# A selective-scan layer and a 4-bit FFN on 8 cores: prefix blocks of 512 and 1024 tokens, drives in PSUM, GpSimd drives and halved products, convolution taps after the first projection, FFN in four single tiles

**Profiler page.** One profiled execution on the slowest core, in us unless ns is written; L12 is line 12 of the kernel. 1 busy time (PEld: TensorE's weight loads), 2 busy tenths in 40 slices (PEclk: granted clock), 3 DMA queues, 4 the chain that ended last, 5 costly groups with the idle time before them and its releaser, 6 DMA issues. The chain is left out here.

```text
span 249.8 us, 1803 instructions; the slowest of 8 cores (239.1 to 249.8 us)
## 1 busy us (share of the span) xinstructions
PE 187.2 (75%) x426; PEld 65.4 (26%) x426; DVE 221.1 (89%) x400; ACT 129.6 (52%) x212; POOL 132.7 (53%) x75
## 2 busy tenths in 40 slices
PE   5598795779865993792967695797687676998872
PEld 1242341112311240210113121222122121534451
DVE  0499969999999999969996999999999998596993
ACT  2216399996799947699858542442352300003110
POOL 2000579889989898099955336436535533120112
PEclk9689998897989996667565668566857566788886
DMA  4930000000000000000000000000000000000001
GB/s 60 299 113 0 0 0 1 1 3 0 0 0 0 1 1 0 0 0 0 0 1 3 0 0 1 0 0 0 0 0 0 0 0 0 3 1 0 0 11 32
DMA packets 2682, 3.31 MB, mean 13 GB/s; under 512 B 240, under 2 KB 1904, under 8 KB 2672
## 3 DMA queue, kind: packets, MB, share of 16 engines
q1 hardware_dynamic: 2672, 3.20, 4.7%
HBM read 2.94 MB, written 0.26 MB: 13 GB/s over the span
## 5 line engine op out<-in xcount | busy, mean ns | idle before, releaser
L1039 POOL TENSOR_TENSOR weight<-weight,u 128x1024 f32<-128x1024 f32 x33 | 78.7, 2417 | 16.6 <-ACT weight L642 16.4
L642 ACT ACTIVATE weight<-lag,a_neg 128x512 f32<-128x512 f32 x96 | 60.9, 711 | 10.1 <-DVE lag L818 8.8
L879 DVE TENSOR_TENSOR_SCAN h<-weight,h,seg_drive 128x512 f32<-128x512 f32 x32 | 57.6, 1842 | 0.0
L499 PE MATMUL k_bank<-prod,packed 128*128 128x512 f32 x64 | 47.8, 891 | 10.8 <-POOL prod L1051 10.7
L1051 POOL TENSOR_TENSOR prod<-h,c_row 128x1024 f32<-128x1024 f32 (+1 forms) x15 | 34.9, 2330 | 39.1 <-DVE h L879 36.7
L846 DVE SCALAR_TENSOR_TENSOR weight<-weight,b_bank 128x512 f32<-128x512 f32 x66 | 42.2, 682 | 6.0 <-POOL weight L1039 6.0
L420 PE MATMUL b_bank<-bc_parts,pick_row 96*128 96x512 bf16 x48 | 17.1, 429 | 22.2 <-DVE weight L846 20.0
L694 ACT COPY c_row<-b_bank 128x512 f32<-128x512 f32 x16 | 9.4, 585 | 38.2 <-POOL prod L1051 36.9
L360 PE MATMUL k_bank<-pre_t,w_conv 128*128 128x512 f32 x48 | 24.6, 661 | 4.1 <-DVE w_conv L960 4.1
L391 PE MATMUL k_bank<-xc,packed 128*32 128x512 f32 x40 | 25.5, 772 | 1.6 <-ACT bc_parts L611 1.6
L1032 POOL TENSOR_TENSOR u<-dt,xc 128x1024 f32<-128x1024 f32 x4 | 12.1, 3021 | 25.4 <-DVE dt L806 24.6
(11 more groups left out here) (116 smaller groups left out, 219.9 us busy)
## 6 DMA issues: line engine op xcount, KB each, us to landing
gate<-in_w_ffn SPq DMA_DIRECT2D x1, 560.0 KB, 7.7
taps_bc<-in_taps SPq DMA_DIRECT2D x2, 256.0 KB, 7.2
pre_t<-in_x_pre SPq DMA_DIRECT2D x1, 512.0 KB, 8.0
pre_t<-in_x_pre SPq DMA_DIRECT2D x1, 257.5 KB, 6.7
seg_t<-in_x_seg SPq DMA_DIRECT2D x1, 257.5 KB, 8.2
x_res<-in_x_rows SPq DMA_DIRECT2D x1, 256.0 KB, 8.4
packed<-in_pack SPq DMA_DIRECT2D x1, 133.5 KB, 6.6
w_in<-in_w_in SPq DMA_DIRECT2D x2, 64.0 KB, 4.3
```

Of the source, the lines that this page charges most:

```text
L499: mm(y_bank[half][:, :], ident, prod[:, s % N_PROD, half], start=False, stop=s == NS - 1).then_inc(summed, 1)
L642: last = fn(weight[:, g % N_WEIGHT, half, 0:LEN[c]], lag[:, half, OFF[c]:OFF[c] + LEN[c]], ACT.Exp, scale=a_neg[:, half, s:s + 1])
L879: last = V.tensor_tensor_scan(h[:, s % N_H, half], weight[:, g % N_WEIGHT, half, :], seg_drive[:, s % N_DRIVE, half], h0[:, half, s:s + 1] ...
L1039: G.tensor_tensor(w, w, u[:, c % 2, :, 0:LEN[c]], ALU.mult).then_inc(z_weighted, 1)
```

**Timings so far.**

- time, median of 3 runs: 250.39 us (249.16 to 251.21)
- profiled execution, span of the slowest core (core 5): 249.8 us
- spans of all 8 cores: 239.1 to 249.8 us
- busy: VectorE / TensorE / GpSimd / ScalarE: 221.1 / 187.2 / 132.7 / 129.6 us
- 0 to 30 us: VectorE busy: 19.60 us
- 30 to 152 us: VectorE / GpSimd busy: 114.07 / 94.38 us
- 152 to 205 us: VectorE / TensorE / GpSimd busy, granted clock: 53.00 / 40.68 / 25.90 us, 0.67
- 205 to 250 us: VectorE / TensorE busy: 34.42 / 33.38 us

**Computes.**

```python
xz = x @ W_in;  x_branch, z = split(xz)                  # 128 -> 2 x 256 channels
xc = silu(causal_conv4(x_branch) + conv_b)               # depthwise, 4 taps
B, C, dt = xc @ W_x                                      # 16, 16 and 1 columns
dt = softplus(dt + dt_bias);  A = -exp(A_log)
h[t] = h[t-1] * exp(dt[t] * A) + dt[t] * xc[t] * B[t]    # 256 channels x 16 states, along time
y = ((h . C) + xc * D) * silu(z)
x1 = layernorm(x + y @ W_out)
gate, up = fp4(x1) @ fp4(w_gate).T, fp4(x1) @ fp4(w_up).T
out = layernorm(x1 + fp4(silu(gate) * up) @ fp4(w_down).T)
# fp4: blocks of 16, scale = max|block| / 6, round to 0 .5 1 1.5 2 3 4 6
```

**Patch.** The prefix becomes one block of 512 and one of 1024 tokens. The drives of VectorE's segment states go to PSUM in halves; GpSimd makes the drives of four states itself in SBUF (their weights then lie in PSUM) and its products by C in halves. The running sum is a scan with max and add whose first operand is a zero bank in PSUM. For the first block W_in is applied first and the taps to its product. The 4-bit rounding uses ScalarE's absolute value and two fused steps; it starts from x minus its mean, and the deviation goes into the scale. The weights' rounding and the last step of every rounding go to GpSimd, the residuals into TensorE's sums, two of the normalisations' applications to ScalarE. The FFN runs in four groups of one tile. The core of the diff:

```diff
-LEN = (T,) * 4
+LEN = (T, 2 * T, T)
-GROUPS = ((0, 1), (1, 3), (3, 4))
+GROUPS = tuple((t, t + 1) for t in range(TT))
-VEC_STATES = ((0, 4, 7, 10, 13), (0, 4, 7, 11, 15), (0, 3, 6, 10, 14))
+VEC_STATES = ((0, 2, 5, 7, 9, 12, 14), (1, 3, 7, 10, 14))
-V_PROD = ((NS - 2, 1), (NS - 1, 0), (NS - 1, 1))
+V_PROD = ((NS - 1, 1),)
+POOL_DRIVES = (2, 5, 9, 14)
...
+            def project(half):                                   # TensorE, first block
+                bank = fir_bank[half]
+                mm(bank[:, 0:T], w_in[:, half * P:(half + 1) * P], pre_t[:, 0:T], start=True, stop=True)
+                mm(bank[:, T:T + HALO], w_in[:, half * P:(half + 1) * P], pre_t[:, T:T + HALO],
+                   start=True, stop=True).then_inc(projected, 1)
...
             for half in range(NH):                               # VectorE, head
-                vec.wait_ge(conv_loaded[half], 32)
-                for tap in range(NTAP):
-                    last = V.tensor_tensor(w_conv[:, tap, at], w_in[:, at], taps_bc[:, at, tap], ALU.mult)
...
-            for step in range(1, QSTEPS + 1):
-                quantise_weights(step)
+                vec.wait_ge(projected, half + 1)
+                x = xc[:, half, tokens(0)]
+                for tap in range(NTAP):
+                    moved = fir_bank[half][:, HALO - tap:HALO - tap + T]
+                    if tap > 0:
+                        V.scalar_tensor_tensor(x, moved, by, x, ALU.mult, ALU.add).then_inc(fir[half], 1)
+                    elif half == 0:
+                        V.tensor_scalar(x, moved, by, None, ALU.mult).then_inc(fir[half], 1)
...
-                    V.tensor_tensor_scan(lag[:, half, 1 + OFF[c]:1 + OFF[c] + LEN[c]], ones[:, 0:LEN[c]],
-                                         dt[:, c % 2, half, 0:LEN[c]], lag[:, half, OFF[c]:OFF[c] + 1],
-                                         ALU.mult, ALU.add).then_inc(lag_ready, 1)
+                V.tensor_tensor_scan(lag[:, half, 1 + OFF[c]:1 + OFF[c] + LEN[c]], zero_bank[c],
+                                     dt[:, half, tokens(c)], lag[:, half, OFF[c]:OFF[c] + 1],
+                                     ALU.max, ALU.add).then_inc(lag_ready, 1)
...
-                row = seg_b_bank[s % 2][:, :].unsqueeze(1).broadcast_to([P, NH, T])
-                V.tensor_tensor(seg_drive[:, s % N_DRIVE], u[:, SEG % 2], row, ALU.mult).then_inc(sdrive_ready, 1)
+                if s > 0:
+                    vec.wait_ge(h_ready, NH * (s - 1) + half + 1)
+                V.tensor_tensor(d_bank[half], u[:, half, tokens(SEG)], seg_b_bank[s % 2],
+                                ALU.mult).then_inc(sdrive_ready, 1)
...
+                if s in POOL_DRIVES:                             # scan_step(s, half)
+                    w, drive = d_bank[half], pool_drive[:, pool_drives(s) % 2, half]
+                else:
+                    w, drive = weight_at(SEG, s, half), d_bank[half]
-                    last = V.tensor_tensor_scan(h[:, s % N_H, half], weight[:, g % N_WEIGHT, half, :],
-                                                seg_drive[:, s % N_DRIVE, half], h0[:, half, s:s + 1], ALU.mult, ALU.add)
+                V.tensor_tensor_scan(h_at(s, half), w, drive,
+                                     h0[:, half, s:s + 1], ALU.mult, ALU.add).then_inc(h_ready, 1)
...
-                    G.tensor_tensor(prod[:, s % N_PROD, at], h[:, s % N_H, at], row, ALU.mult).then_inc(prod_ready, 1)
+                G.tensor_tensor(prod_at(s, half), h_at(s, half), c_row_at(s), ALU.mult).then_inc(prod_ready, 1)
+            def drive_own(s):                                    # GpSimd
+                row = b_row[:, (n - 1) % 2].unsqueeze(1).broadcast_to([P, NH, T])
+                G.tensor_tensor(pool_drive[:, n % 2], u[:, :, tokens(SEG)], row, ALU.mult).then_inc(pdrive_ready, 1)
...
+                mm(out_at[g], ident, x_res[:, g], start=True, stop=False)      # residual in PSUM, out_proj
+                fn(to, n, ACT.Abs, scale=MAGIC).then_inc(q, 1)                 # ScalarE, each rounding
-                ops.tensor_scalar(m_.bitcast(I32), n_.bitcast(I32), EXPONENT, HALF_BIT,
-                                ALU.bitwise_and, ALU.bitwise_or).then_inc(q, 1)
-                ops.tensor_scalar(m_, m_, 1.5, MAGIC, ALU.max, ALU.mult).then_inc(q, 1)
-                ops.tensor_tensor(n_, n_, m_, ALU.add).then_inc(q, 1)
-                ops.tensor_tensor(n_, n_, m_, ALU.subtract).then_inc(q, 1)
+                ops.scalar_tensor_tensor(n_, magnitude, LEAST, n_, ALU.max, ALU.subtract).then_inc(q, 1)   # twice
```

More of the change, by code:

```diff
@@ L48 @@
 N_PRE_T = 3 * T
-LEN = (T,) * 4
+LEN = (T, 2 * T, T)
 N_PRE = len(LEN) - 1
 SEG = N_PRE
-OFF = tuple(sum(LEN[:c]) for c in range(N_PRE))
+OFF = tuple(sum(LEN[:c]) for c in range(N_PRE + 1))
+PIECES = tuple(n // T for n in LEN)
+ALL_T = sum(LEN)
 TT = T // P
-GROUPS = ((0, 1), (1, 3), (3, 4))
+GROUPS = tuple((t, t + 1) for t in range(TT))
 Q_FIRST = tuple(lo * FI // QB for lo, _ in GROUPS)
-VEC_STATES = ((0, 4, 7, 10, 13), (0, 4, 7, 11, 15), (0, 3, 6, 10, 14))
[L61 to L90, removed]
+VEC_STATES = ((0, 2, 5, 7, 9, 12, 14), (1, 3, 7, 10, 14))
+AT_TAPS = (0, 0, 1, 3)
+AT_SEG_TAPS = 0
+AT_Z = 3
+AT_R = (5, 6)
+AT_BC = (6, 5)
+AT_LESS = (9, 9)
+AT_LESS2 = (9, 9)
+AT_SILU = (6, 6)
+AT_DT = (10, 10)
+AT_HIGH = (10, 10)
+AT_MID = (13, 12)
+AT_THIRD = (15, 13)
+AT_CLAMP = (7, 7)
+AT_SOFTPLUS = (8, 8)
+AT_LAG = 10
+AT_U = (10, 15)
+AT_ZERO = 8
+AT_QUANT = (6, 7, 9, 13)
+WQ_STEPS = 10
+WQ_ABS = 6
+AT_TURN = 14
+FFN_ORDER = (0, 1, 2, 0, 0, 3, 0, 1, 0, 1, 0, 1, 0, 2, 0, 2, 1, 2, 0, 1, 0, 1, 1, 2, 3, 2, 3, 2, 3, 2, 1, 3,
+             1, 3, 3, 3, 2, 0, 2, 3, 0, 3, 0, 0, 0, 1, 1, 0, 1, 0, 2, 1, 2, 1, 3, 2, 3, 1, 2, 1, 2, 3, 3, 3,
+             2, 2, 3, 3, 0, 1, 0, 1, 2, 2, 3, 3, 2, 3)
+N_WEIGHT = 8
+N_WIDE = N_WEIGHT // 2
+N_BROW = 2
 N_CROW = 3
@@ L98 @@
 LAG = 2
[L99 to L105, removed]
+WARM_UP = 12
+WARM_FIR = 14
+WARM_X = (16, 0, 0, 0)
+WARM_H = (4, 2, 2, 0)
+QSTEPS = 8
+Q_ABS = 5
 PACK = {}
-for _name, _width in (("conv_b", NH), ("dt_bias", NH), ("D", NH), ("valid", N_PRE_T // T), ("A_log", NH * NS),
+for _name, _width in (("conv_b", NH), ("taps", NH * NTAP), ("dt_bias", NH), ("D", NH), ("valid", N_PRE_T // T), ("A_log", NH * NS),
                       ("W_x", NH * (2 * NS + 1)), ("eye", P), ("pick", 2 * NS)):
@@ L116, in is_vec, with drives, weighed, sums @@
     return s in VEC_STATES[c]
[L119 to L129, removed]
+def drives(c, s, half=NH - 1):
+    done = sum(t < s + (half == NH - 1) for t in VEC_STATES[c]) * PIECES[c]
+    return sum(len(VEC_STATES[b]) * PIECES[b] for b in range(c)) + done + (half < NH - 1)
+def weighed(c, s, half=NH - 1):
+    done = sum(t not in VEC_STATES[c] for t in range(s + (half == NH - 1))) * PIECES[c]
+    return sum((NS - len(VEC_STATES[b])) * PIECES[b] for b in range(c)) + done + (half < NH - 1)
+def sums(c, s, half=NH - 1):
+    return NH * (c * NS + s) + half + 1
+def seg_drives(s, half=NH - 1):
+    return NH * sum(t not in POOL_DRIVES for t in range(s)) + (half + 1) * (s not in POOL_DRIVES)
+def pool_drives(s):
+    return sum(t <= s for t in POOL_DRIVES)
+def last_vec(c, s):
+    return max(((b, t) for b in range(N_PRE) for t in VEC_STATES[b] if (b, t) < (c, s)), default=None)
 def mamba_ffn_program(nc, x_pre, x_seg, x_rows, pack, taps, w_in_d, w_out_d, w_ffn, out):
@@ L214, in mamba_ffn_program @@
         q_n = sb("q_n", [P, TT * FI])
[L215 to L226, removed]
+        q_m = sb("q_m", [P, WCOLS])
@@ new lines, in weight_at, with wide @@
+        def weight_at(c, s, half):
+            if PIECES[c] == 2:
+                return weight[:, s % N_WIDE * 2 + half]
+            return weight[:, s % N_WEIGHT, half * T:(half + 1) * T]
+        kd_banks = ctx.enter_context(nc.psum_tensor("kd_banks", [P, 4, T], F32))
+        row_banks = ctx.enter_context(nc.psum_tensor("row_banks", [P, 4, T], F32))
+        def wide(banks, first):
+            return banks[:, first:first + 2].rearrange("p b t -> p (b t)")
+        d_banks = kd_banks[:, 2:4]
@@ new lines, in mamba_ffn_program @@
+        d_bank = [kd_banks[:, 2 + half] for half in range(NH)]
+        b_bank = [row_banks[:, i] for i in range(4)]
+        k_bank = [kd_banks[:, i] for i in range(2)]
+        conv_bank = [k_bank, [wide(kd_banks, 0), wide(kd_banks, 2)], k_bank]
+        fir_bank = [wide(kd_banks, 2), wide(kd_banks, 0)]
+        r_bank = [k_bank[0], wide(kd_banks, 0), k_bank[0]]
+        bc_bank = [k_bank[1], wide(kd_banks, 2), k_bank[1]]
+        zero_bank = [b_bank[3], wide(kd_banks, 0)]
+        drive_banks = [row_banks[:, 2:4], kd_banks[:, 2:4]]
@@ L237, in mamba_ffn_program @@
         down_at = [tile_at(banks[0], g) for g, banks in enumerate(second_banks)]
[L239 to L243, removed]
+        turn_h_at = [banks[0][:, 0:FP] for banks in first_banks]
+        h_m_at = [banks[0][:, 0:FI] for banks in second_banks]
+        w_loaded = sem("w_loaded")
```

(212 more changed lines are left out.)

759 lines of the change are left out of this document (402 added, 357 removed).

**Effect.** Change in run time: -17.8%.

| | before | after |
|---|---|---|
| time, median | 249.82 us (249.16 to 251.21, 5 runs) | 206.62 us (204.82 to 210.47, 5 runs) |
| ratio after / before | | 0.8223 (95% interval 0.8156 to 0.829) |
| span of the profiled execution | 249.8 us | 203.0 us |
| head, to the first sum | 33.4 us | 25.5 us |
| prefix, to the first segment drive | 101.2 us | 93.7 us |

Some runs of every kernel fall into a slower state with a lower TensorE clock on some cores (after: 209.23 and 210.47 us); the ratio and all differences given for the experiments leave these runs out, and 205.98 us is then the median of the kernel after.

A forecast was written before the change was run, and what follows sets the result against it. VectorE, busy for 221.1 of 249.8 us, was taken to bound the kernel. 250.4 less 18 (segment), 5 (prefix), 6 (head) and 4 (tail) gave 217 us, 8 times in 10 between 206 and 231 us.

The forecast's parts named there:

- the scan's length is contention: Segment scans: two SBUF operands contend with GpSimd; one operand in PSUM gives some 1.25 us instead of 1.84, 40 us for 32.
- the time set aside for the other engines: Gain given back for waits on TensorE and GpSimd: 2 us in the segment, about 5 in the prefix, 4 in the tail.
- The segment: Scans of 40 us and drives of 15.6 us give 56 us, counted as 58 us: 18 us saved.
- The cap: In the segment, TensorE's adding of products, 47.8 us at clock 0.67, and its rows come near the limit: 58 us, not 56.
- The tail: Fused rounding and residuals in PSUM take about 8 us from VectorE's 34.4; handovers give back half: 4 us saved.
- The prefix: Longer sums save about 6 us, two more drives cost 2.5, running sum falls from 15.7 to about 9: 5 us saved.
- The head: Before the first sum: without tapped weights, three of four taps' matmuls and most rounding, it starts about 6 us earlier.
- The way to the other side: Scan's 1.84 us is its own cost and tighter handovers add waits everywhere: about 255 us; slower by over 1% given 0.06.

**Why the prediction had the mechanism right and the size too small.**

The kernel went from 249.82 us to 205.98 us (206.62 us over all five runs), a ratio of 0.8223 (0.8156 to 0.829). The forecast was 217 us, a gain of 33; the gain was about 44 us, and the time lies just under the range of 206 to 231 us.

**The main cause, shown by runs.** VectorE's scans no longer wait for GpSimd. In the kernel before, both operands of every scan lay in SBUF. A scan of 512 tokens took 1.25 us where GpSimd was idle and up to 2.55 us beside its products, 1.84 us on average in the segment; in the running sum of the prefix it took up to 3.46 us, 2.66 on average. With one operand in PSUM every 512-token scan takes 1.26 us, GpSimd busy or not. Putting VectorE's segment drives back into SBUF in the new kernel cost 21.3 us (227.29 against 205.98 us), putting the running sum's zero operand back cost 6.9 us (212.84 us). Moving the drives to PSUM alone in the old kernel gave 13.7 us, with scans of 1.27 us. So some 28 of the 44 us are tied to the scans by runs; the rest, in the head, the prefix and the tail, is read from the two traces and no run took it apart. The same move is worth more in the new kernel, where scans from SBUF take 2.11 us; GpSimd is busier there (63.1 of 73.4 us of that segment, against 34.9 of 76.9 in the old kernel), which would explain it, but no run tested that alone.

**Read rightly: the scan's length is contention.** The prediction compared the same scan shape beside more and less GpSimd work and expected 1.25 us with an operand in PSUM; 1.26 was measured. The Trainium skill says the same in "SBUF — State Buffer", section "SBUF: two separate sides": a VectorE instruction with two SBUF inputs and a GpSimd instruction that reads SBUF share a pair of ports as an exclusive lock, and the later one waits until the other is done. The traces agree: a pair of scans that begins 0.9 us into a 2.35 us product takes 3.71 in place of 2.46 us, 1.25 of the 1.45 us that the product still has to run.

**The step that failed: the time set aside for the other engines.** The prediction took VectorE's shorter list and then gave part of the gain back, because TensorE and GpSimd would hold VectorE up: 2 us in the segment, about 5 in the prefix, 4 in the tail, some 11 us together. The runs show no such loss. VectorE's idle time fell, from 28.7 to 24.2 us in all. It was 0.5 us in the segment, fell from 7.2 to 5.9 us in the prefix and did not grow in the tail. The next paragraphs take the stages one by one.

**The segment: 23.2 us, not 18.** From VectorE's list of scans and drives the prediction had 56 us. It then counted 58, because TensorE's matmuls that add up the products by C took 47.8 us at a clock of 0.67. The segment took 53.7 us, with VectorE busy for 53.2. The cap was wrong: these matmuls' 0.89 us were taken, as if they were fixed, from a stage that waited for VectorE and from a core with a low clock. On another core of the kernel before, at 0.81, they took 0.80 us and the scans 1.84 all the same; in the shorter segment the clock was 0.87 and they took 0.66 us. With the drives in PSUM alone in the old kernel a state took 3.91 us on a core at clock 0.81 and on one at 1.00 alike. Even in a stretch at 0.50 (131 to 135 us of the new kernel) VectorE was busy all the time. A whole segment at 0.67 was not tried, nor why the clock rose. Giving GpSimd's four drives back to VectorE cost 6.5 us (212.45 us), 4.2 of them in the segment: it goes by VectorE's list. The cap accounts for 2 of the 5.2 us by which this term was too small; scans and drives took 54.4 us instead of 56, and two of VectorE's three own products by C went to GpSimd, 1.0 us that the prediction left out.

**The tail: 8.1 us, not 4.** The prediction took off about 8 us of VectorE's work and gave half back for handovers to ScalarE and GpSimd. From the first gating of y to the end VectorE's work fell by 6.1 us, from 27.9 to 21.8, and its idle time did not grow (7.4 us, then 6.9); 1.7 us more came from a shorter wait for the last adding matmuls. So the work was put too high and the handovers cost nothing net.

**The prefix: 7.6 us, not 5, by errors that partly cancel.** The prediction expected 6 us from summing in longer pieces, 2.5 us more for drives, 6.7 us from the running sum, and lost 5 of this to waits. The summing in fact fell by only 2.5 us, from 60.2 to 57.8: single durations fall by 6, but they overlap, since the next sum starts while the result of the last is read. The drives rose by 2.6 us and the long blocks' running sum fell by 6.6. The waits did not come: although GpSimd was busy for 88.9 of 93.7 us, VectorE's waits for its weights fell from 6.0 to 1.6 us. That the term came out only 2.6 us too small is luck.

**The head: 7.9 us, not 6.** The first sum starts at 25.5 in place of 33.4 us; 2.1 us of it is the first block's running sum, 4.50 us before and 2.45 after, which the forecast had counted in the prefix. The rest is 5.9 us, as forecast, but no run took it apart.

**The way to the other side** was that 1.84 us is the scan's own cost. One look at the first pair of scans of the segment before, with GpSimd idle, would have ruled it out: 2.46 us for two.

**What to carry to other kernels.**

Where VectorE and GpSimd work side by side, look at the shortest and the longest of equal VectorE instructions with two SBUF operands: if they differ, put one operand in PSUM, and both engines gain. Cutting GpSimd's instructions into smaller ones does not take the place of that: with halved products the scans from SBUF still took 2.11 us here. And do not cap a stage by another engine's busy time when that engine was waiting and its clock was low: test the cap in a stretch where it runs at full clock. Take what a shorter list saves from the time in which an engine is busy at all, not from a sum of durations that overlap.

**What the runs showed of the hardware.**

- A scan costs twice an elementwise product per element: 1264 ns for 512 and 2338 ns for 1024 elements, that is 2.1 ns an element and about 0.19 us fixed; a product that reads PSUM takes 679 and 1227 ns, 1.07 ns an element. The Trainium skill, "DVE: opcode table, instruction layouts, handler registers and perf-mode slots", section "Datapath and trigger behaviour", has the scan at half throughput; the traces agree.
- The contention hits both sides: with the drives back in SBUF a scan took up to 3.35 us in place of 1.26, and GpSimd's products 1.70 in place of 1.28 us on average.
- It makes no difference which operand lies in PSUM: weight or drive, the scans take 1264 ns on average.
